# A graph network on one core: SyncE loads the dense rows of a step before its wait for the sums

## What was changed

Only the order of SP's list changes, and the lag of the dump. Before, the load of the dense rows was the last entry of a turn, behind the dump of the step before. Now it stands directly behind the two edge loads, and ahead of every dump and store; the dump is that of step s-2 in place of s-1, and it now stands before the store of s-3. Zeroing and the store of the dense rows stay at the end. The waits of the single stages, the transfers and their sizes are the same, and so are the programs of the other four engines.

```diff
             dump, store = dump_and_store(L, x1_table)
-            pipeline(sp, DENSE_FULL, edges((0, load_src_row), (0, load_ea), (3, store), (1, dump))
-                     + [nodes(1, zero_sums), nodes(2, store_nodes(D, x1_table, SLOTS)), nodes(0, load_nodes(D, x, 0, "n_row"))])
+            pipeline(sp, DENSE_FULL, edges((0, load_src_row), (0, load_ea)) + [nodes(0, load_nodes(D, x, 0, "n_row"))] + edges((2, dump), (3, store))
+                     + [nodes(1, zero_sums), nodes(2, store_nodes(D, x1_table, SLOTS))])
```

## The program it belongs to

```
z   = concat(x[src], x[dst], edge_attr) @ W.T + b
msg = sigmoid(z) * where(z > 0, z, 0.01 * z)
x1  = layernorm(x + segment_sum(msg, dst))
```

## The kernel as it stood

| | us |
|---|---|
| median of 3 runs | 3969.74 (3959.18 to 3971.02) |
| the profiled execution, its own time | 3975.3 |
| its span in the trace | 3973.6 |
| the messages' loop, first to last msg but two | 46.18 to 1132.73 |

### One profiled run, no edit

One profiled execution on the slowest core, in us unless ns is written; L12 is line 12 of the kernel. 1 busy time (PEld: TensorE's weight loads), 2 busy tenths in 40 slices (PEclk: granted clock), 3 DMA queues, 4 the chain that ended last, 5 costly groups with the idle time before them and its releaser, 6 DMA issues. The chain is left out here.

```text
span 3973.6 us, 54415 instructions
## 1 busy us (share of the span) xinstructions
PE 1904.6 (48%) x9516; PEld 1470.2 (37%) x9516; DVE 2313.1 (58%) x8806; ACT 2111.6 (53%) x5382; POOL 1915.4 (48%) x1842
## 2 busy tenths in 40 slices
PE   2333233223225445543777765554567556534443
PEld 2332233223223333332555542222456455523332
DVE  4333333333347666664787764665577677768884
ACT  2333333333424434433887764777344466649996
POOL 4333333333327888886333324554566555515554
PEclk8666666666667777675898886999788777765555
DMA  4344443443433334434999976897567577734442
GB/s 124 123 125 135 138 122 122 142 134 122 135 107 70 62 61 61 63 60 95 331 347 320 337 271 200 285 303 275 175 214 226 184 230 233 236 130 129 127 131 69
DMA packets 325290, 670.75 MB, mean 169 GB/s; under 512 B 56389, under 2 KB 115912, under 8 KB 325229
## 3 DMA queue, kind: packets, MB, share of 16 engines
q1 hardware_dynamic: 244716, 554.40, 40.9%
q0 software_dynamic: 80512, 115.76, 14.0%
HBM read 347.18 MB, written 326.96 MB: 170 GB/s over the span
## 5 line engine op out<-in xcount | busy, mean ns | idle before, releaser
L654 POOL DMA_INDIRECT src_rows<-x_table,row_i x400 | 407.0, 1018 | 390.2 <-DVE acc L1455 127.0
L654 POOL DMA_INDIRECT own_rows<-in_x_dram,dst_safe_i x200 | 188.9, 945 | 664.9 <-DVE pre L1485 618.5
L1402 DVE BATCH_NORM_STATS2 n_stats<-node_in 128x6 f32<-128x256 f32 (+1 forms) x784 | 279.4, 419 | 379.3 <-DMA node_in<-in_x_dram 336.2
L1088 ACT ACTIVATE node_out<-node_in,n_shift,n_root 128x128 f32<-128x128 f32 (+1 forms) x1176 | 466.9, 483 | 0.4 <-DVE n_shift L1419 0.4
L859 PE MATMUL ps<-rise_hi,same_bf 126*128 126x201 bf16 x200 | 57.0, 313 | 772.5 <-DVE same_bf L1494 771.2
L1122 ACT ACTIVATE node_sums<-ps,srcb 128x200 f32<-128x200 f32 x200 | 82.8, 418 | 560.3 <-PE ps L860 560.2
L713 POOL DMA_INDIRECT gat_sums<-sums,add_idx x200 | 329.4, 1647 | 68.1 <-issue 60.1
L654 POOL DMA_INDIRECT sums<-gat_sums,dst_safe_i x200 | 189.4, 947 | 305.9 <-DVE pre L1704 247.5
L767 POOL DMA_INDIRECT out_dram<-new_rows,out_index x200 | 200.9, 1004 | 246.8 <-ACT new_rows L1088 193.1
L859 PEld LDWEIGHTS ps<-rise_hi,same_bf 126*128 126x128 bf16 x200 | 23.7, 118 | 786.7 <-issue 756.8
L807 PE MATMUL ps<-ident,msg 128*128 128x128 f32 x602 | 122.5, 337 | 316.0 <-DVE msg L1592 158.5
(11 more groups left out here) (337 smaller groups left out, 6854.2 us busy)
## 6 DMA issues: line engine op xcount, KB each, us to landing
own_rows<-x_table SPq DMA_DIRECT2D x300, 256.0 KB, 2.9
x_table<-node_out SPq DMA_DIRECT2D x144, 512.0 KB, 5.5
acc_dump<-acc SPq DMA_DIRECT2D x200, 264.0 KB
node_in<-x_table SPq DMA_DIRECT2D x96, 512.0 KB
x_table<-new_rows SPq DMA_DIRECT2D x150, 256.0 KB, 6.1
gat_sums<-node_x2t SPq DMA_DIRECT2D x49, 528.0 KB, 2.8
node_sums<-gat_sums SPq DMA_DIRECT2D x48, 528.0 KB
node_in<-in_x_dram SPq DMA_DIRECT2D x48, 512.0 KB
```

What stands on the lines that cost most here:

```text
L654: g_.indirect_dma_start(out=to[:, g.b, j, 0:width], out_offset=None, in_=tab, in_offset=bass.IndirectOffsetOnAxis(ap=indices(j), axis=0)). ...
L1088: last = sc.activation(to[0:pn, g.b, j, :], rows[0:pn, g.b, j, 0:F], ACT.Identity, bias=NORM[k][2][0:pn, g.b, j:j + 1], scale=root[0:pn, j ...
L1402: last = v.bn_stats(NORM[k][0][0:pn, g.b, j:j + 2, :].rearrange("p j c -> p (j c)"), rows[0:pn, g.b, j:j + 2, 0:F].rearrange("p j f -> p f ...
```

## Timing with the edit

Change in run time: -8.1%.

The changed kernel takes 3645.6 us in the median of 8 runs (3639.64 to 3659.51), against 3966.02 us for the kernel before in 8 runs of the same session. The ratio is 0.9193, with a 95% interval of 0.9175 to 0.9211. The profiled execution took 3650.16 us, with a span of 3648.5 us.

A forecast was written before the change was run, and what follows sets the result against it. No engine was full; a chain of waits bound the loop, with node_in's load held behind DVE's own sums. 3975.3 - 336.2 + 0.5 = 3639.6 us profiled, so a median of 3634 us, range 3590 to 3695.

The forecast's parts named there:

- The bound: Messages' loop: DVE waits for node_in, whose load SP issues only after DVE's own sums; 336.2 us in 48 waits.
- The load's cover: SP's load of node_in, released by ACT's node_out, leaves 14.0 us before DVE asks; all 48 waits go, -336.2 us.
- Dump, stores, edge loads at 0: SP's other transfers shift but stay covered, the line of sources by 15 us, the dump landing 20 us early: cost 0.
- DVE's chain: Late next, same_bf through PE's messages and ACT's gate to roots; gate wait stays 6.26 us a step, counted as 0.
- Rival 4: SP's line of sources lands late for past_blocks at the front of DVE's turn; slower, 4064 us; chance 0.02.
- Rival 2: SP's load is let go by ACT no earlier than it was by the dump; 3970 us; chance 0.02.
- Rival 3: PE's clock stays high between bursts, saving 2 us a step on the messages; 3540 us; chance 0.05.
- Rival 1: SP's bunch of seven transfers makes gathers or sources land late; 2 us wait a step, 3728 us; chance 0.13.

The follow-up runs named there:

- the filler: 36 matmuls a step on constants, results unread, added on PE behind the transposes and ACT's second count, on top of the changed kernel: 3562.42 us, 0.8959.
- two swaps: On top of the changed kernel, PE's messages put ahead of its probe and ACT's gate ahead of its count: 3386.52 us, 0.8551.

## Afterwards

### Why the prediction was right, and what it had too low or did not see

- **The bound.** That the load was held by a wait for DVE's own sums, and so lay on the chain in full, is shown: with the dump's lag alone changed, 334 of the 336.2 us of waiting go, and with SP's old list under another order of PE and ACT they are back (339.7 us).
- **The load's cover.** Predicted 14.0 us, found 14.2 in the mean. For the load of 106 partitions 0.5 us was to be left, and 0.82 is, but that nearness is partly luck: the load took 13.3 us to its reader and not 14.5, and its cover was 13.3 - 0.82 = 12.5 us and not 14.0, so two misses of over 1 us nearly cancel.
- **Dump, stores, edge loads at 0.** Right; the run with a lag of three steps shows how far the dump's cover reaches. The cover of the line of sources was the thin one where the dump keeps its old lag.
- **The term that was too small** is the one I took as 0, DVE's chain. The forecast was 3634, the median 3645.6; against the profiled execution, 3639.6 and 3650.2. A step was to take 16.27 us and takes 16.51, and 47 x 0.24 = 11 us is the whole miss. (Single distances of two same_bf were to lie between 15.4 and 16.8 us; 26 of 46 do not, and go from 14.5 to 17.1.) Two things carry the miss, in the stretches of the earlier trace rows and above: the wait for the gate went from 296.9 to 303.1 us, and DVE's own busy time from 390.12 to 396.38 us. The latter comes from two groups, the first operation behind the dense moments (L1508, from 188 to 288 ns) and same_bf (from 483 to 553 ns):

```profile
L1477 DVE SCALAR_TENSOR_TENSOR msg<-gate 128x512 f32<-128x512 f32 x47 | 32.5, 692 | 303.1 <-ACT gate L1111 303.1
...
L1494 DVE TENSOR_SCALAR same_bf<-node_h,block_from 126x512 bf16<-126x512 f32 x47 | 26.0, 553 | 8.2 <-issue 8.1
...
L1508 DVE TENSOR_SCALAR both_root<-n_stats 128x8 f32<-128x8 f32 x47 | 13.5, 288 | 1.6
```

  That is 6.2 us of the gate and 4.7 + 3.3 us of the two groups; of the other small operations two (L1523 and L1524) gained 2.5 us together and two lost 1.9. Why the wait for the gate grew is open. The slower operations are told apart by when they run beside POOL, as the step shown above has it:

```profile
412.29 0.94 POOL L654 DMA_INDIRECT own_rows<-in_x_dram,dst_safe_i  x1 [0.30 <-issue]
...
412.90 0.33 DVE L1508 TENSOR_SCALAR both_root<-n_stats 128x8 f32<-128x8 f32 x1
...
416.04 0.94 POOL L654 DMA_INDIRECT src_rows<-in_x_dram,src_i  x1 [0.30 <-issue]
```

  L1508 begins 0.61 us after a gather and ends with it, at 413.23. In the stretch of 47 steps, the 44 of L1508 that began 0.61 to 0.68 us after a gather's start took 0.26 to 0.33 us, and the 3 that began at 0.40 to 0.42 took 0.17. The 20 of same_bf that began at 0.53 to 0.56 (the one at 416.57 too) took 0.64 to 0.67 us, and the 27 others 0.47 to 0.49. The kernel before shows the same: 3 of L1508 began at 0.51 to 0.52 and took 0.42, as did 15 of L1524 that began at 0.52 to 0.68 and took 0.26 to 0.42, against 0.17 for nearly all the rest; in the changed kernel no L1524 begins there. So a step that runs otherwise beside POOL moved L1508 and same_bf onto this part of the gathers, and L1524 off it. No run moves the gathers alone, and what passes between the two engines there is not shown.
- **What I did not see** is that one half of the edit adds nothing to the other. I argued from the load being "now first in SP's queue". The lag of the dump alone gives all of the 320 us, and the load's new place then nothing more. Moving the load alone gives 257 us (3963.73 - 3706.24) of the 320, and a new wait.
- **Rival 4** (a late line of sources) did not happen in the changed kernel, but its mechanism is real: it is what the load moved alone costs, a wait of 2.1 us a step that makes the step 1.5 us longer. **Rival 2** (the load let go no earlier) did not happen. **Rival 3** (the clock stays high) did not happen either; a gap of 9.48 us still brings the clock down, here from 1.00 to 0.51 some 5 us after PE's last matmul of the burst before, which ended at 407.9. All 47 bursts of the loop begin with a matmul of 0.34 or 0.35 us, as this one does:

```profile
412.00:413.00 1.00, 0.00 (x0) 0.00 (x0) 0.97 (x4) 1.00 (x4) 0.71 (x1) 1.00 0.27 66
413.00:414.00 1.00, 0.00 (x0) 0.00 (x0) 0.79 (x5) 0.69 (x2) 0.70 (x2) 0.51 0.11 25
...
417.37 0.35 PE L859 MATMUL ps<-rise_hi,same_bf 126*128 126x201 bf16 x1 [9.48 <-DVE same_bf L1494]
```

  Its price was estimated well: 94 us from the rows, 83 to 93 us measured with the filler. The Trainium skill (TensorE: Matmul & The Clock Gate, Part 1) says that activity releases the throttle; the filler agrees, with a granted clock of 1.00 in place of 0.70 (both from 100 to 700 us), and so does its counterpart, since the same PE work in shorter time but with a 9 us rest did not keep it up.
- **Rival 1** (contention) did not happen. The DMA share rose to 0.56, the step had room for it, and at 10.7 us a step it reached 0.84, still with a single wait of DVE for node_in, of 8.3 us, for the last load of 106 partitions.

### What to carry to other kernels

Ask of each wait on a queue that issues transfers what stands behind it and how soon that is wanted; a store whose buffer has a step to spare can be issued one step later, and here that alone freed everything behind it. When a wait is half an edit and a move the other half, price each alone: their gains need not add up. Once transfers are hidden, look at the order inside each engine's turn: here work whose inputs had long been there stood behind a result of the same turn, and two swaps gave another 0.9193 - 0.8551 = 0.064 of the kernel before, some 255 us.

### What the runs showed of the hardware that I had not expected

- The dense load of 106 partitions is not the cheapest but the slowest: 14.5 us to its reader before, 13.3 us after (813.10 to 826.42), against 6.6 us for 128 partitions. While it was the only one left in the kernel before, the DMA engines were busy 13% of the time:

```profile
1146.00:1150.00 4.00, 0.00 (x0) 0.00 (x0) 0.00 (x0) 0.00 (x0) 0.00 (x0) 0.50 0.13 51
```

  0.13 x 16 is 2 engines. The Trainium skill (DMA: Bandwidth & Descriptors, Why a DMA increments its semaphore by 16 and not by 1) says that a transfer is spread over the largest number of engines up to 16 that divides its outer sizes; for 106 that is 2, and the row agrees.
- Thirty-six useless matmuls a step on an idle PE made the kernel faster (0.8959 against 0.9193), since the useful ones then ran at 2.4 GHz throughout (a granted clock of 1.00).
- A TENSOR_SCALAR of DVE that began 0.5 to 0.7 us after one of POOL's indirect DMA instructions (0.94 us long) took longer, in nearly every case: L1508 0.26 to 0.33 us in place of 0.17, ending with POOL's instruction, and same_bf 0.64 to 0.67 in place of 0.48. The three-operand form L1528, of 0.17 us, did not: it took 0.17 to 0.18 us also where it began 0.64 us after one.
- One execution of the kernel with PE's messages first took 5274.2 us, its three others 3445.5 to 3452.7. The record lists a granted clock of 1.00 for it, against 0.75 for the others, so a lower clock was not the cause. No profile of it exists, and nothing here explains it.
